# Routed expert stage: the up biases ahead, and the first block's two weight halves one behind the other

**Profile.** How to read it: one execution, slowest core, us unless ns; L and a number is a source line. 1 busy time by engine, 2 the same in 40 slices (tenths; PEclk the granted TensorE clock), 3 DMA queues, 4 the chain that set the end, 5 groups by cost and what they waited for, 6 DMA issues and landing times. The chain is left out here.

```text
span 1943.9 us, 29804 instructions
## 1 busy us (share of the span) xinstructions
PE 1619.2 (83%) x9856; PEld 1370.7 (71%) x9856; DVE 1468.5 (76%) x2914; ACT 1029.3 (53%) x1708; POOL 280.1 (14%) x228
## 2 busy tenths in 40 slices
PE   1066786659999789999999999938998599996998
PEld 1034454648788689999999999924554488885887
DVE  8958889658687657777777777748999678775766
ACT  0068886424344335444444445428887455544776
POOL 0000000017501004334334333210000000000000
PEclk9577987559999889999999999969999799997999
DMA  6244433414746383526544354230000100000001
GB/s 187 86 164 163 163 139 121 137 50 86 157 170 176 140 341 73 148 50 190 161 131 95 67 156 132 59 97 1 1 0 0 49 1 0 0 0 1 23 22 44
DMA packets 104162, 183.62 MB, mean 94 GB/s; under 512 B 27296, under 2 KB 82336, under 8 KB 99440
## 3 DMA queue, kind: packets, MB, share of 16 engines
q1 hardware_dynamic: 87024, 161.66, 25.4%
q0 software_dynamic: 17024, 20.53, 6.3%
HBM read 269.37 MB, written 70.14 MB: 175 GB/s over the span
## 5 line engine op out<-in xcount | busy, mean ns | idle before, releaser
L110 PE MATMUL p_r<-xs_hi,w_r 128*128 128x256 f32 x1248 | 355.4, 285 | 8.7 <-DMA w_r<-w_split 8.7
L112 PE MATMUL p_r<-xs_hi,w_r 128*128 128x256 f32 x1248 | 351.8, 282 | 0.0
L111 PE MATMUL p_r<-xs_lo,w_r 128*128 128x256 f32 x1248 | 351.7, 282 | 0.0
L110 PEld LDWEIGHTS p_r<-xs_hi,w_r 128*128 128x128 f32 x1248 | 235.7, 189 | 9.1 <-issue 9.1
L111 PEld LDWEIGHTS p_r<-xs_lo,w_r 128*128 128x128 f32 x1248 | 235.8, 189 | 0.0
L112 PEld LDWEIGHTS p_r<-xs_hi,w_r 128*128 128x128 f32 x1248 | 235.7, 189 | 0.0
L1897 ACT ACTIVATE lin_r<-p_r,b 128x256 f32<-128x256 f32 x312 | 130.1, 467 | 154.2 <-issue 126.9
L1800 POOL DMA_INDIRECT h_acc<-y_out,slot_token x78 | 127.7, 1637 | 357.2 <-ACT y_out L1885 300.8
L2109 PE MATMUL p_j<-xa,wm_f 128*128 128x512 f32 (+1 forms) x384 | 169.3, 599 | 1.8 <-ACT gate L2199 1.8
L1952 DVE SCALAR_TENSOR_TENSOR g_r<-p_r,b,lin_r 128x256 f32<-128x256 f32 x156 | 68.4, 480 | 95.7 <-ACT lin_r L1897 95.6
L2109 PEld LDWEIGHTS p_j<-xa,wm_f 128*128 128x128 f32 x384 | 73.0, 192 | 89.9 <-issue 89.6
(11 more groups left out here) (403 smaller groups left out, 4514.0 us busy)
## 6 DMA issues: line engine op xcount, KB each, us to landing
w_r<-w_split SPq DMA_DIRECT2D x78, 2048.0 KB
w_r<-w_split SPq DMA_DIRECT2D x39, 1024.0 KB
w_split<-chunk_a SPq DMA_DIRECT2D x16, 1024.0 KB, 5.0
w_split<-chunk_s SPq DMA_DIRECT2D x16, 1024.0 KB
chunk_a<-in_w SPq DMA_DIRECT2D x16, 512.0 KB, 3.4
chunk_s<-in_w SPq DMA_DIRECT2D x16, 512.0 KB, 3.7
b<-in_b_out SPq DMA_DIRECT2D x39, 128.0 KB, 2.1
h<-in_x SPq DMA_DIRECT2D x4, 1024.0 KB, 8.0
```

The source lines that it names most:

```text
L110: pe.matmul(out, w_hi, m_hi, start=(first and k == 0), stop=False)
L111: pe.matmul(out, w_hi, m_lo, start=False, stop=False)
L112: mm = pe.matmul(out, w_lo, m_hi, start=False, stop=(last and k == n - 1))
```

**Old kernel.**

- time, median of 3: 1935.57 us (1933.47 to 1937.45)
- time of the profiled execution: 1945.67 us, its span 1943.9 us
- TensorE matmuls busy: 1619.2 us, 83% of the span
- VectorE busy: 1468.5 us, 76%
- ScalarE busy: 1029.3 us, 53%
- first and last start of an up matmul of the routed stage (p_r): 687.2 us and 1257.1 us
- TensorE idle before the first up matmul, put down to the DMA of w_r: 8.7 us, once

**Reference program.**

```python
def body(acc, p):
    ew1, eb1, ew3, eb3, ew2, eb2, ce = p
    h = swiglu((xt @ ew1 + eb1) * (xt @ ew3 + eb3))
    return (acc + ce[:, None] * (h @ ew2 + eb2), None)
routed, _ = jax.lax.scan(body, jnp.zeros_like(xt), (w1, b1, w3, b3, w2, b2, comb.T))
```

**Modification.** For block 0 the up biases are issued ahead of the weights. After each of block 0's two weight loads the sync engine waits until that load has landed, so the second half is issued when the first is there, and block 1's loads are issued when the second is there. The other blocks keep their order.

```diff
@@ -1773,9 +1773,14 @@
                     sp.dma_start(b2[:, n % 2], a["b_out"][ds(e * P, P), :]).then_inc(s_b2[n % 2], 16)
 
                 for n in range(NRB):
+                    if n == 0:
+                        load_up_biases(n)
                     for t in range(NT2):
                         load_w13(n, t)
-                    load_up_biases(n)
+                        if n == 0:
+                            sp.wait_ge(s_w13[0][t], 16)
+                    if n:
+                        load_up_biases(n)
                     if n:
                         load_w2(n - 1)
                     if n == 1:
```

**Outcome.** About level: a run takes 0.42% more time than it did.

The changed kernel takes 1945.17 us (median of 7 runs, 1940.94 to 1948.59) against 1937.42 us for the kernel before (7 runs, 1933.47 to 1938.09): ratio 1.0042, 95% interval 1.0033 to 1.0051. It is slower by some 8 us.

What follows compares the result with a forecast made beforehand. TensorE was taken to bound the routed stage, so its stalls lengthen the kernel. Delays of 0.5 + 1 + 3 + 1.8 + 0.5, near 7 us, gave 1942 us, range 1937.5 to 1946.5.

Steps and rivals of the forecast that it cites:

- TensorE bounds the stage and gives nothing back: Routed stage: TensorE is busy for all of 100 us at full clock, so nothing later gives back the near 7 us.
- the two direct waits: Routed stage: TensorE stalls 1 us for block 0's half 1 and 3 us for block 1's first half.
- a lone half might land 1 us sooner: Block 0's first weight half, loaded alone, might land 1 us sooner, so with the biases TensorE starts 0.5 us late.
- The price of the biases: Ahead of block 0's first weight half, the biases cost the sync engine about 1.1 us: 0.34 issue, 0.8 register load.
- the term of the down weights: Block 0's down weights, 3 MB behind, land 7.5 us later against 5.7 us of work: 1.8 us of stall.
- the sum: Routed stage's delays together: 0.5 + 1 + 3 + 1.8 + 0.5, near 7 us.
- block 2's loads: Routed stage, block 2: its loads may cost a further 0.5 us.

**Why the prediction was right, and where a step of it was off.**

The forecast was 1942 us, 1937.5 to 1946.5, and slower by over 0.2% as the likeliest outcome. The measured 1945.17 us lies in the range.

**Main cause.** The sync engine waits for a weight load to land before it issues the next, and so the stream of loads runs dry twice, for about 3 us each time (no bytes from 677 to 680 us; from 686 to 689 only those of small gathers). Every load behind a gap is late, and TensorE, which is busy nearly all through the rest of the stage, cannot make the time up. The first down matmul of the stage came 37.29 us after the stage's first matmul, against 29.28 us before. Two runs show it. With the up biases ahead and no wait that moment was 29.82 us and the kernel's time as before (0.9998, 0.9988 to 1.0008). With both waits kept but each one load later, so that a load was always under way, the kernel took 1.0003 (0.9990 to 1.0016) of the time before, against 1.0042 (1.0033 to 1.0051) for the change. In the trace of that run 1.8 us of delay remained at the first down matmul (31.59 us), so issuing late has a price of its own, smaller than that of the gaps.

**Right: TensorE bounds the stage and gives nothing back.** From the first down matmul to the end of the last, the stage took 557.2 us before and 557.3 us after.

**Right: the two direct waits.** The forecast gave TensorE 1 us of waiting before block 0's second half of up weights and 3 us before block 1's first; 0.97 and 2.94 us were measured.

**Off: that a lone half might land 1 us sooner.** From its issue to TensorE's first matmul it took 8.15 us after the change (669.74 to 677.89) and 8.14 us before (679.08 to 687.22), with the second half behind it. So nothing was gained by issuing it alone. The price of the biases, 1.1 us, was right, and the start was 1.15 us late, not 0.5; 0.36 us of this came back, since block 0's first half then took 7.11 us instead of 7.47.

**Off: the term of the down weights, and the clock, which the sum left out.** The forecast had the down weights land 7.5 us behind block 1's first half, which made 1.8 us of waiting, and 0.5 us more for block 2's loads. Only 0.18 us of waiting was seen before the down matmuls, and nothing at block 2. In their place stands a fall of the granted clock from 2.4 to 1.2 GHz in the wait of 2.94 us: TensorE ran block 1's first half partly at half speed and took 8.77 us for 48 matmuls that take 5.7 at full clock. That is 3.1 us, 0.18 of it idle, in place of 2.3. Keeping TensorE busy with 24 matmuls in that wait, with the down weights loaded early, kept the clock up and was worth 2.6 us in the traces; the kernel's time did not show it. The half clock and the late down weights lie over one another: with the down weights loaded early and the clock still falling, the first down matmul came at 37.03 us, and with the first wait alone, where block 1's first half ran at full clock, TensorE stood 2.97 us at the down weights. So the down weights too were over 3 us late, and it is luck for the forecast that the clock it left out cost hardly more than they would have. The page "TensorE: Matmul & The Clock Gate" of the Trainium skill, in its section "HAM oscillation — how this bites in real kernels", describes how a wait for a DMA throttles TensorE so that the next tile starts at the lower clock. In this the trace agrees, with the clock at 0.50 behind the 2.94 us.

**The sum.** Idle 1.15 + 0.97 + 2.94 + 0.18 = 5.2 us, and 2.9 us of matmuls at a lower clock, are the 8.1 us by which the stage grew (the 0.36 us that came back at the start is made up by small terms elsewhere); forecast were 7 (0.5 + 1 + 3 + 1.8 + 0.5 is 6.8). The forecast was right in its mechanism and its two direct waits, and low by 0.3 us at the start and 0.8 us at the down weights.

**What the sum does not tell: the price of one wait alone.** Its terms are delays one after another with both waits in place, and half of them would be a wrong price for one wait. The first wait alone lengthened the stage to 592.7 us and the second alone to 592.6, each 5.6 to 5.7 us above the 587.0 without waits, while both made 594.6. One gap is already enough to make the down weights late by some 3 us and let the clock fall behind that.

**Still open.** With both waits one load later the stream never ran dry, yet in the trace TensorE waited 1.72 us for the down weights. They were issued 19.8 us into the stage there, and 11.1 us into it both before the change and with the biases ahead without a wait. The up biases of block 1, just ahead of them, landed at 29.45 us instead of 27.21, while a load issued 1.4 us behind them landed at 31.5 us instead of 31.3: the loads behind had moved up. Why they moved up is not shown.

**What to carry to other kernels.**

A wait for a load to land, placed between large loads of one queue, bought no earlier landing of the first here and cost the queue the landing, the engine's issue and the start of the next: some 3 us of an empty stream each time. If loads must be held back, wait for the one before the last, so that one is always under way; even so the loads behind are issued later and can lose their slack. Price such a gap at the load with the least slack behind it, not at the wait itself. Look for what TensorE loses at the lower clock behind such a wait, and don't simply add it: here it filled the time in which TensorE would have waited for the next load.

**What the runs showed of the hardware that was not expected.**

- Loads of one queue did not slow the first of them here: a 2 MB half took 8.15 us from issue to use alone, and 8.14 us with three more halves issued behind it. In all eight traces it took 7.8 to 8.2 us: 7.81, 7.97, 7.99 and 8.15 us alone, and 7.91, 7.95, 8.03 and 8.14 us with others behind it.
- Between the last bytes and TensorE's first matmul lie 0.9 to 1.3 us: the DMA engines' share is 0.55 in the microsecond from 676 and 0.00 from 677 on, and TensorE starts at 677.89. The page "DMA: Bandwidth & Descriptors" of the Trainium skill, in "Anatomy of one DMA — SWDGE (gpsimd) path", puts most of a DMA's fixed cost of about 2 us behind the last byte; these loads come from the sync engine, and the trace shows about 1 us there.
- One and the same pause can leave the clock up or not. All eight traces have 1.94 us of idle time before the stage's last 12 matmuls. In five of them, the kernel before among these, the clock stayed full to the end of the stage. In the kernel after and in the run with extra matmuls it fell within the twelve, and with both waits one load later at their start, which cost 1.1 us. Single traces can differ by that much.
- The down weights of block 0 had hardly any slack. With the biases ahead and no wait they were used 29.82 us into the stage, and landed at 29.35 to 29.75. This is an estimate: the up biases issued 1.77 us before them landed at 27.21 us, and in the runs in which TensorE waited for the down weights it started 2.14 to 2.55 us after those had landed.
- Part of a late start can come back, 0.36 us of 1.15 here: TensorE's clock rose 3.8 us after its first up matmul before the change, and about 3.0 us after it in the kernel after.
